# Query angles and half of the score sums left in PSUM, GpSimd limited to whole-tile products, and fp32 matrix products for directions and output projection

## The edit

The query angles stay in the PSUM banks that the directions' products filled; only the key angles go to SBUF. All eight differences are made on VectorE. The score sums of two of four tiles go to a PSUM bank and are used there by VectorE's own products, which add the shift in the same instruction; those of the other two tiles go to SBUF, are shifted on ScalarE and multiplied on GpSimd. GpSimd makes eight products, adds the output bias to the residual rows, and no longer makes differences or low halves. Directions and output projection take fp32 operands in one product each, so the splits of rotated tiles, output weights and summed heads are gone, and so are the 13 keep-warm products on TensorE. The first weight unit is loaded ahead of the second part of the projection weights and decoded before the rotation. Banks are assigned anew, and the ORDER lists are rewritten.

```diff
+PAIRS = HALF_HEADS * KV_HEADS
+SCORE_SCALE = -2.0 * GROUP / D
+SCORE_SHIFT = GROUP * E / D / SCORE_SCALE
...
         bank = [ctx.enter_context(nc.psum_tensor(f"bank{b}", [P, 512], F32))[:, :] for b in range(8)]
-        job, value_bank, norm_bank = bank[0:4] + bank[2:4], bank[4:6], bank[6]
-        feat = (bank[0:2], bank[7:8])
-        row_bank = bank[4:8]
-        gate, up, down = bank[0:2], bank[2:4], bank[4:8]
+        job, value_bank, norm_bank = bank[0:4] + bank[0:2], bank[2:4], bank[6]
+        feat = (bank[4:6], bank[7:8])
+        score_bank = bank[3]
+        row_bank = bank[0:2] + bank[6:8]
+        gate, up, down = bank[4:6], bank[2:4], row_bank
...
+        def raw_score(u):
+
+            if u in POOL_UNITS:
+                return score[:, u, :]
+            at = DVE_UNITS.index(u)
+            return score_bank[:, at * PAIRS:(at + 1) * PAIRS]
+
+        def product_operands(n):
 
             rt, tt = divmod(n, TT)
             half, quarter = divmod(rt, 2)
-            eng.wait_ge(score_ready, half * TT + tt + 1)
-            eng.wait_ge(value_used, tt // 2 + 1)
             shape = [P, HALF_HEADS // 2, KV_HEADS, D]
...
-                    sp.dma_start(rows, x_rows.rearrange("t p n -> p t n")).then_inc(rows_loaded, 16)
+            sp.dma_start(rows, x_rows.rearrange("t p n -> p t n")).then_inc(rows_loaded, 16)
+            sp.dma_start(WO[:, :], wo_d).then_inc(wo_loaded, 16)
+            for u in range(1, ALL_UNITS):
                 load_unit(u)
...
+            def rows_bias(rt):
+
+                if rt == 0:
+                    pool.wait_ge(biases_loaded, 16 * 2)
+                    pool.wait_ge(rows_loaded, 16)
+                nc.gpsimd.tensor_tensor(rows[:, rt, :], rows[:, rt, :], bo, ALU.add).then_inc(rows_biased, 1)
...
+            def product(n):
+
+                rt, tt = divmod(n, TT)
+                pool.wait_ge(score_ready, POOL_UNITS.index(rt // 2 * TT + tt) + 1)
+                pool.wait_ge(value_used, tt // 2 + 1)
+                to, scores, values = product_operands(n)
+                nc.gpsimd.tensor_tensor(to, scores, values, ALU.mult).then_inc(prod_ready_pool, 1)
...
-            def turned_high(rt):
+                nc.scalar.activation(score[:, u, :], score[:, u, :], ACT.Copy,
+                                     bias=SCORE_SHIFT).then_inc(score_ready, 1)
+
+            def turned(rt):
                 act.wait_ge(sum_ready, rt + 1)
                 ge(act, att_ready, rt - 1)
-                nc.scalar.activation(ot[:, rt % 2, 0, :, :].rearrange("p k n -> p (k n)"), row_bank[rt], ACT.Copy,
-                                     scale=O_SCALE).then_inc(ot_hi, 1)
+                nc.scalar.activation(ot[:, rt % 2, :], row_bank[rt], ACT.Copy).then_inc(ot_ready, 1)
...
-                mine = ang[half][:, tiles, :].rearrange("p t n -> p (t n)")
+                mine = ANG[:, 0:512] if half == 0 else bank_
                 heads = head_slice(half)
                 own.done(nc.vector.tensor_tensor(
                     mine.rearrange("p (t h e) -> p t h e", t=count, e=E),
                     bank_.rearrange("p (t h e) -> p t h e", t=count, e=E),
                     norms[:, tiles, heads].unsqueeze(3).to_broadcast([P, count, heads.stop - heads.start, E]), ALU.mult))
                 own.done(nc.vector.tensor_scalar(turns, mine, ROUND, None, ALU.add))
-                nc.vector.scalar_tensor_tensor(mine, turns, ROUND, mine, ALU.subtract, ALU.subtract).then_inc(ang_ready, 1)
-                dve.wait_ge(ang_ready, n + 1)
+                if half == 0:
+                    by_tile = [v.rearrange("p (t n) -> p t n", t=count) for v in (turns, mine, bank_)]
+                    keys, queries = slice(0, KV_HEADS * E), slice(KV_HEADS * E, FIRST_HEADS * E)
+                    own.tick(nc.vector.scalar_tensor_tensor(
+                        key_angles[:, tiles, :], by_tile[0][:, :, keys], ROUND, by_tile[1][:, :, keys],
+                        ALU.subtract, ALU.subtract))
+                    own.tick(nc.vector.scalar_tensor_tensor(
+                        by_tile[2][:, :, queries], by_tile[0][:, :, queries], ROUND, by_tile[1][:, :, queries],
+                        ALU.subtract, ALU.subtract))
...
+            def difference(u):
+
+                half, tt = divmod(u, TT)
+                ge(dve, dif_used, u - 3)
+                if half == 0:
+                    queries = feat[0][tt // 2].rearrange("p (t n) -> p t n", t=2)[:, tt % 2, KV_HEADS * E:]
+                else:
+                    queries = feat[1][0].rearrange("p (t n) -> p t n", t=TT)[:, tt, :]
+                shape = [P, HALF_HEADS, KV_HEADS, E]
+                nc.vector.tensor_tensor(
+                    dif[:, u % 4, :].rearrange("p (h g e) -> p h g e", h=HALF_HEADS, g=KV_HEADS),
+                    queries.rearrange("p (h e) -> p h e", e=E).unsqueeze(2).to_broadcast(shape),
+                    key_angles[:, tt, :].rearrange("p (g e) -> p g e", e=E).unsqueeze(1).to_broadcast(shape),
+                    ALU.subtract).then_inc(dif_ready, 1)
...
             def scores(u):
 
                 dve.wait_ge(sin2_ready, u + 1)
-                nc.vector.tensor_reduce(score[:, u, :], dif[:, u % 4, :].rearrange("p (n e) -> p n e", e=E),
+                if u == DVE_UNITS[0]:
+                    dve.wait_ge(value_used, 2)
+                nc.vector.tensor_reduce(raw_score(u), dif[:, u % 4, :].rearrange("p (n e) -> p n e", e=E),
...
+            def product(n):
+
+                rt, tt = divmod(n, TT)
+                dve.wait_ge(dif_used, rt // 2 * TT + tt + 1)
+                dve.wait_ge(value_used, tt // 2 + 1)
+                to, scores, values = product_operands(n)
+                nc.vector.scalar_tensor_tensor(to, scores, SCORE_SHIFT, values, ALU.add, ALU.mult).then_inc(prod_ready, 1)
...
-            def keep_warm(n):
-
-
-                pe.wait_ge(value_used, 1)
-                for _ in range(n):
-                    nc.tensor.matmul(bank[4], xt[:, 0, 0, 0:P], xt[:, 0, 0, :], start=True, stop=True)
...
+                    pe.wait_ge(prepared, 2)
+                    pe.wait_ge(rotated, JOBS_OF[half].stop)
...
                     for c in range(2):
-                        for a, b in HALVES:
-                            last = nc.tensor.matmul(feat[half][tt // per_bank][:, at:at + 4 * E],
-                                                    ring[:, s, a, c, tt * P:(tt + 1) * P], r16[:, b, c, :],
-                                                    start=(c == 0 and a + b == 0), stop=(c == 1 and a == 1))
+                        last = nc.tensor.matmul(feat[half][tt // per_bank][:, at:at + 4 * E],
+                                                ring32[s][:, c * TB + tt * P:c * TB + (tt + 1) * P],
+                                                rdir[:, c * 4 * E:(c + 1) * 4 * E], start=c == 0, stop=c == 1)
                 last.then_inc(feat_ready, 1)
...
             def project_o(rt):
                 if rt == 0:
-                    pe.wait_ge(wo_lo, 2)
-                    pe.wait_ge(bo_lo, 1)
-                pe.wait_ge(ot_lo, rt + 1)
+                    pe.wait_ge(wo_loaded, 16)
+                pe.wait_ge(ot_ready, rt + 1)
                 for kt in range(KT):
-                    for a, h in HALVES:
-                        nc.tensor.matmul(row_bank[rt], ot[:, rt % 2, a, kt, :], wo[:, h, kt, :],
-                                         start=(kt == 0 and a + h == 0), stop=False)
-                for half in range(2):
-                    last = nc.tensor.matmul(row_bank[rt], BOH[0:1, 2 * HID:], BOH[0:1, half * HID:(half + 1) * HID],
-                                            start=False, stop=half == 1)
+                    last = nc.tensor.matmul(row_bank[rt], ot[:, rt % 2, kt * P:(kt + 1) * P], wo[:, kt, :],
+                                            start=kt == 0, stop=kt == KT - 1)
                 last.then_inc(att_ready, 1)
...
                     pe.wait_ge(x1_lo, hi // P)
+                if t == 0:
+                    pe.wait_ge(dif_ready, UNITS)
+                if t == 1:
+                    ge(pe, prod_ready, products_by(False, 4 * TT))
                 ge(pe, inter_ready, t - 1)
...
-POOL_RINGS = (0, 1, 4)
-POOL_DIFFERENCES = (1, 2, 3, 4, 5, 6)
-
-
-POOL_ORDER = [("ring_low", 0), ("ring_low", 1), ("dif", 1), ("dif", 2), ("dif", 3), ("product", 0), ("product", 1),
-              ("ring_low", 4), ("product", 6), ("wo_low", 0), ("dif", 4), ("dif", 5), ("dif", 6), ("wo_low", 1),
-              ("product", 8), ("product", 12), ("product", 9), ("product", 10), ("product", 13), ("product", 14),
-              ("product", 15)]
...
+POOL_TILES = (0, 1)
+POOL_UNITS = tuple(u for u in range(UNITS) if u % TT in POOL_TILES)
+DVE_UNITS = tuple(u for u in range(UNITS) if u % TT not in POOL_TILES)
+
+
+POOL_ORDER = [("rows_bias", 0), ("rows_bias", 1), ("rows_bias", 2), ("rows_bias", 3), ("product", 0), ("product", 4),
```

(97 more changed lines are left out.)

98 lines of the change are left out of this document (17 added, 81 removed).

## What the kernel has to compute

```python
def _softmax_kernel(x, R):
    n = jnp.sqrt(jnp.sum(x * x, axis=-1, keepdims=True))
    x = x / jnp.maximum(n, 1e-06)
    p = jnp.einsum('...d,ed->...e', x, R)
    feats = jnp.concatenate([jnp.sin(p), jnp.cos(p)], axis=-1)
    return feats / math.sqrt(F)
...
q = (hidden_states @ Wq.T + bq).reshape(b, s, H, D).transpose(0, 2, 1, 3)
...
q = q * cos + _rotate_half(q) * sin
k = k * cos + _rotate_half(k) * sin
...
qp = _softmax_kernel(q, rand_matrix)
kp = _softmax_kernel(k, rand_matrix)
kv = jnp.einsum('bhsf,bhsd->bsfd', kp, v)
out = jnp.einsum('bhsf,bsfd->bhsd', qp, kv)
out = out.reshape(b, s, HID)
return out @ Wo.T + bo
...
gate = jnp.einsum('th,nh->tn', xt, Wg)
up = jnp.einsum('th,nh->tn', xt, Wu)
gelu = jnp.tanh(0.7978845608028654 * (gate + 0.044715 * gate ** 3)) * gate * 0.5 + gate * 0.5
inter = gelu * up
out = jnp.einsum('tn,hn->th', inter, Wd)
...
x = _layernorm(x + _L0_attn_ref(x, ...), axis=-1)
x = _layernorm(x + _L0_ffn_ref(x, ...), axis=-1)
```

## The kernel as it stood

| | us |
|---|---|
| median of 3 runs | 396.68 (395.14 to 398.71) |
| profiled execution | 395.53 |
| its span on the slowest core | 393.7 |
| busy: TensorE matmul / VectorE / ScalarE / GpSimd | 350.4 / 343.1 / 183.1 / 56.4 |

### One profiled run, no edit

One profiled execution on the slowest core, in us unless ns is written; L12 is line 12 of the kernel. 1 busy time (PEld: TensorE's weight loads), 2 busy tenths in 40 slices (PEclk: granted clock), 3 DMA queues, 4 the chain that ended last, 5 costly groups with the idle time before them and its releaser, 6 DMA issues.

```text
span 393.7 us, 5530 instructions; the slowest of 8 cores (389.6 to 393.7 us)
## 1 busy us (share of the span) xinstructions
PE 350.4 (89%) x2007; PEld 201.4 (51%) x2007; DVE 343.1 (87%) x670; ACT 183.1 (47%) x282; POOL 56.4 (14%) x29
## 2 busy tenths in 40 slices
PE   6999856976898699999999999999999999896980
PEld 2476556926875376444444444444444444464740
DVE  1598999999958789899999999999999999996377
ACT  3595944421333345654454446545544555454220
POOL 2242988882000000000000000000000000000000
PEclk9979869889699999999999999999999999998996
DMA  7950000231122023242233333331423233310002
GB/s 192 251 199 2 1 2 0 82 106 53 55 64 71 1 79 109 75 139 87 74 111 105 108 107 106 110 107 57 125 92 104 107 107 108 107 27 2 0 2 107
DMA packets 17546, 32.86 MB, mean 83 GB/s; under 512 B 1904, under 2 KB 2288, under 8 KB 17392
## 3 DMA queue, kind: packets, MB, share of 16 engines
q1 hardware_dynamic: 17520, 32.52, 26.3%
HBM read 31.46 MB, written 1.05 MB: 83 GB/s over the span
## 4 chain that ended last, share of the span: by engine, by line
PE 62%; DVE 28%; issue 5%; ACT 4%; DMA 1%; DVEq 0%; SPq 0%; ACTq 0%
PE bank L871 36%; PE bank L881 16%; PE bank L784 3%; DVE zone_a L302 3%; PE bank L840 2%; DVE weights L699 2%; DVE misc L587 2%; DVE zone_d L316 2%; PE bank L796 1%; DMA zone_a<-wqkv 1%; DVE zone_a L710 1%; DVE misc L618 1%; DVE fp_bits L687 1%; DVE fp_sign L685 1%; DVE zone_c L743 1%
## 5 line engine op out<-in xcount | busy, mean ns | idle before, releaser
L871 PE MATMUL bank<-x_transposed,zone_a 128*128 128x512 f16 (+1 forms) x384 | 66.7, 332 | 5.5 <-DVE zone_c L747 5.4
L871 PE MATMUL bank<-x_transposed,weights 128*128 128x256 f16 (+1 forms) x384 | 65.0, 326 | 5.3 <-DVE zone_c L747 3.5
L486 ACT ACTIVATE zone_d<-zone_c 128x512 f16<-128x512 f32 (+1 forms) x40 | 21.8, 545 | 83.4 <-DVE zone_c L747 83.4
L699 DVE SCALAR_TENSOR_TENSOR weights<-fp_bits,scale_ring 128x1024 f32<-128x1024 fp8e5 x48 | 58.4, 1218 | 0.2
L871 PEld LDWEIGHTS bank<-x_transposed,zone_a 128*128 128x128 f16 x384 | 38.2, 100 | 33.6 <-DVE zone_a L710 4.3
L871 PEld LDWEIGHTS bank<-x_transposed,weights 128*128 128x128 f16 x384 | 37.2, 98 | 32.6 <-issue 6.9
L871 PE MATMUL bank<-x_transposed,zone_b 128*128 128x512 f16 x192 | 42.7, 379 | 0.0
L736 DVE SCALAR_TENSOR_TENSOR zone_c<-zone_c,bank 128x512 f32<-128x512 f32 (+1 forms) x40 | 23.1, 578 | 12.8 <-ACT zone_c L473 12.7
L881 PE MATMUL bank<-zone_a,zone_d 128*128 128x512 f16 x144 | 33.5, 379 | 0.8 <-DVE zone_d L716 0.8
L881 PE MATMUL bank<-weights,zone_d 128*128 128x512 f16 x144 | 33.7, 379 | 0.0
L871 PEld LDWEIGHTS bank<-x_transposed,zone_b 128*128 128x128 f16 x192 | 18.8, 98 | 22.7
(11 more groups left out here) (100 smaller groups left out, 522.7 us busy)
## 6 DMA issues: line engine op xcount, KB each, us to landing
code_ring<-codes SPq DMA_DIRECT2D x48, 256.0 KB, 3.0
scale_ring<-scales SPq DMA_DIRECT2D x48, 256.0 KB, 2.7
zone_a<-wqkv SPq DMA_DIRECT2D x8, 256.0 KB, 8.6
zone_a<-xblk SPq DMA_DIRECT2D x4, 256.0 KB, 6.9
rows<-wo SPq DMA_DIRECT2D x1, 1024.0 KB, 13.4
rows<-x_rows SPq DMA_DIRECT2D x1, 1024.0 KB, 6.8
out<-rows SPq DMA_DIRECT2D x4, 256.0 KB, 2.2
rotary_table<-table SPq DMA_DIRECT2D x1, 512.0 KB, 9.4
```

The costliest lines, as they stand in the source:

```text
L486: nc.scalar.activation(inter[:, nt, 0, lo:hi], inter32[:, t % 2, lo:hi], ACT.Copy).then_inc(inter_hi, 1)
L699: nc.vector.scalar_tensor_tensor(by_nibble(two(W32, u, UW)), by_nibble(two(BITS, u, UW).bitcast(F8)), FP4_BITS * FFN_SCALE, two(SCL, u, UC ...
L871: last = nc.tensor.matmul(ps[:, lo:hi], hidden_weight(c, m, kt, a, nt), xt[:, h, kt, lo:hi], start=(kt == 0 and a + h == 0), stop=(kt == K ...
```

## A guess before measuring

VectorE, slowed by GpSimd, was taken to set the pace between about 45 and 100 us. Its path lost 17 us, the ScalarE order gave back 4, the seam won 2: 396.7 - 15 = 382 us, between 373 and 391.

## On the chip

Faster: a run takes 1.3% less time than it did.

| | before | after |
|---|---|---|
| executions that are compared, us | 395.14 to 398.71 (4) | 390.56 and 392.58 (2) |
| ratio of their times, 95% interval | 1 | 0.9873 (0.9825 to 0.9921) |
| profiled execution, us | 395.53 | 390.56 |
| its span, slowest core, us | 393.7 | 388.8 |
| TensorE / VectorE / ScalarE / GpSimd busy, us | 350.4 / 343.1 / 183.1 / 56.4 | 357.1 / 323.5 / 172.2 / 26.7 |

The kernel became 1.3% faster, about 5 us, where 15 us had been forecast. Two more executions, of 405.7 and 406.4 us, in which two cores were granted a clock near 0.88, are left out of the comparison, and executions like them are left out of the medians of the experiments.

What follows compares the result with a forecast made beforehand.

Steps and rivals of the forecast that it cites:

- a difference and a product with one operand in PSUM: VectorE in the attention: each priced at 1.2 us, making differences +3 us and products -6 us.
- a decoding step beside an idle GpSimd: VectorE, second half: some five steps fall from 1.87 to 0.14 us while GpSimd idles, -9 us.
- The loss of 17 us on VectorE: Differences +3, products -6, split of a rotated tile -3, decoding steps -9, early weight unit about -2 us.
- on the path: Claim that the -17 us summed from VectorE's work shortens the chain that sets the kernel's time.
- The price of the ScalarE order: Second half's sines stand on ScalarE behind a weight unit that waits for VectorE: estimated +4 us.
- The end of the attention: After the last sum of heads, dequantising no longer waits for its low half: about -2 us.
- The loading stage: One weight unit is decoded during the loading: about -2 us.
- The way to a slower kernel that the prediction named: PSUM reads save nothing, differences stay 3.39 and products 2.6 us: about 410 us; chance of slower 0.06.

## Afterwards

### Why the prediction was wrong: right in its direction, three times too large

**The main cause.** The expected gain on VectorE came, and TensorE gave most of it back: the products with the directions, now fp32, grew from 3.24 and 2.72 us to 13.88 and 7.06 us, and VectorE waited 7.3 us for them, against 1.1 before. With one fp16 product each in their place (where the kernel before had three; the low halves are left out, so it computes less exactly) the span fell from 388.8 to 381.2 us, and the ratio to the kernel before from 0.987 to 0.966. A second wait, sines on ScalarE behind a weight unit, cost about 4 us: with the sines put ahead, and VectorE's low half of that unit (2.05 us) put off with it, the span was 384.8 us. With both altered it was 374.8 us, a ratio of 0.953 to the kernel before, whose span was 393.7 us.

**What the prediction said of VectorE held.** It priced a difference and a product with one operand in PSUM at 1.2 us, in place of 3.4 and 2.6, and a decoding step beside an idle GpSimd at 0.14 in place of 1.87. Measured: 1.21, 1.2 and 0.14. Between 30 us and the first layer norm VectorE was busy 13.7 us less, although 4.7 us of work on the low halves of the projection weights, done ahead of 30 us in the kernel before, had moved into that stretch. The loss of 17 us on VectorE was a fair sum.

**The step that failed was to call that sum "on the path".** It counted VectorE alone, because VectorE had set the pace before; for TensorE it had no term at all. Once VectorE's work shrank, TensorE was next, and the change had made its part longer: VectorE idled 14.9 us in that stretch, against 2.6 before. The rows of the kernel before already held a price. Its fp32 sums of squares, only four columns wide, were 32 recorded products in 4.19 us, 0.13 each; 64 of them make 8.4 us, against the 3.24 that stood there, and 32 make 4.2, against 2.72. The last sum of heads, which the prediction quotes with 9.15 us, was 64 such records too, 0.14 each. By these rows TensorE had some 6.6 us more to do ahead of the second half's angles, an estimate without any fall of the clock; how much of it would reach the end they do not say, but the sum had no place for it.

**Of the fp32 cost, form and clock.** The same kind of product between dense fp16 work took 0.115 us per record at a clock of 1.00, so 64 and 32 would take 7.4 and 3.7 us; at the 0.50 that was granted here they took 13.9 and 7.1. By these prices the form accounts for about 4 of the 10.6 us that the first half grew by, and the clock for 6.5. In the second half the fp16 products before had run at 0.50 as well, so there the whole growth of 4.3 us is the form. The fp32 directions did not bring the low clock, though. It stood at 0.50 already in the four-column sums of squares ahead of them, and it was 0.50 with fp16 directions in that place too (1.87 us for 32 products, 0.058 each, against 0.034 before the change). In the kernel before it had fallen in the same sums; 24 fp16 products of 256 columns came next and took 5.28 us at 0.50 (the next 24, at 1.00, took 2.78), and the directions behind them were granted 0.92. The change puts the directions ahead of those products, and the clock stayed at 0.50 through all of them. So their place in TensorE's order may explain the 6.5 us as well as their form, and no run altered it by itself. What would bring the clock up there stays open: with fp16 products of 512 columns added between the tiles it remained at 0.50, and the kernel took 397.2 us.

**The price of the ScalarE order was about right.** The prediction gave back 4 us for it. The sines started 8.6 us after their input was there, but with the directions as they are only 4.0 us of it were won, since TensorE was then busy without a gap to the third sum of heads, and ScalarE waited 3.6 us for the first. With fp16 directions the same move won 6.4 us (381.2 to 374.8); the difference is about the spread of the executions.

**The end of the attention** was forecast to win 2 us, because dequantising no longer waits for the last sum of heads. From the end of the first two tiles' layer norm to the turning of the last two tiles the change took 29.2 us in place of 33.7: 4.5 won. VectorE's wait of 2.8 us for the turned sum, there before, is gone, as forecast; but the last sum of heads itself also fell from 9.34 us at a clock of 0.77 to 7.31 at 1.00, which the prediction did not name. No run took the two apart.

**The loading stage** had been given 2 us of gain for the unit that is decoded early. Instead the first difference starts at 37.6 us, 3.2 later than before, and still at 37.3 with the directions out of the way. VectorE's rotation of queries and keys, and behind it the low halves of the second part of the projection weights (L476), before and after:

```profile
20.50 5.36 DVE L549 SCALAR_TENSOR_TENSOR zone_a<-bank,misc,rotary_table 128x512 f32<-128x512 f32 x8 [0.82 <-ACT zone_b L403]
```

```profile
22.94 5.35 DVE L493 SCALAR_TENSOR_TENSOR zone_b<-bank,misc,rotary_table 128x512 f32<-128x512 f32 x8
29.14 5.58 DVE L476 SCALAR_TENSOR_TENSOR zone_c<-zone_a,zone_c 128x512 f16<-128x512 f32 x4 [0.84 <-ACT zone_c L367]
```

2.4 of the 3.2 us are there when the rotation begins: it follows the early unit's decoding (18.3 to 23.0 us) without a wait, at 22.9 in place of 20.5. The other 0.8 us come behind it, where the low halves, from 29.1 to 34.7 us, take the place of the splits of the rotated tiles. The prediction had taken the early decoding for free; by these rows it was not. No run took the two apart.

**The way to a slower kernel that the prediction named**, at 410 us, was that operands in PSUM save nothing and differences stay at 3.4 us. It did not come about: they took 1.21.

### What to carry to other kernels

When a change unloads the engine that sets the pace, price what the change does to every other engine on the same chain, and put the new sum against the next engine's; a busy share near 100% on one engine hides the others. Before three fp16 products become one fp32 product, take a price from an fp32 product of few columns in the same trace: a narrow one costs nearly as much as one of 128 columns. A step that is moved on TensorE takes the clock that is granted in its new place, so read the clock there too. In a fixed order, work that waits for another engine should stand behind work that is ready.

### What the runs showed of the hardware

One fp32 product is recorded as two, each 0.115 us at full clock with 64 columns, and 0.114 with 128 (64 records of sums of heads in 7.31 us at a clock of 1.00): the width hardly matters there. The loads of the fp32 stationary operand, 0.19 us each against 0.10 for fp16, were busy in 3.61 of the 3.68 us of such a group, so they may set its pace; no run tested that. At 512 columns it matters: the output projection's four products per tile, eight records, took 3.70 us, against 3.35 for twelve fp16 products and two of the bias before, so there the exchange was nearly even. The Trainium skill, "FP8 and Floating Point Precision", section "TensorE Precision Notes", gives true fp32 four passes through the array. At 512 columns the trace agrees, 0.925 us a product against 0.229 for fp16 (2.75 us for twelve); at 64 columns it was dearer, 0.23 against 0.034 (96 in 3.24 at a clock of 0.92).

TensorE was busy in 6.1 to 7.0 us of each 7.0 us window of the fp32 directions and was still granted 0.50, on each of five cores (0.50 in the first half, 0.50 to 0.56 in the second). In the first half the clock had fallen before they began, and it was 0.50 with fp16 directions there as well.

A run that put 7.4 us of added fp32 products on TensorE in the feed-forward did not lengthen the span (388.1 against 388.8). In the changed kernel TensorE waits twice near 340 and 350 us, 5.2 us in all, for VectorE; with the added products 0.3 us of that were left. In this stretch a gain on TensorE alone may not show at the end. That rests on one execution.
